# Where a routed expert layer puts its block results: scattered to token rows as blocks finish, against gathered by token at the end

## The chip, the cores and the metric

The kernel runs on one core of one Trainium2 chip. A core has TensorE (PE, matrix products; its weight loads are shown as PEld), VectorE (DVE), ScalarE (ACT), GpSimd (POOL) and SyncE (SP, which here only issues DMAs), and 16 DMA engines that they share. The metric is the device time of one execution in microseconds, the median of several runs.

## The reference

The input x is 8 sequences of 512 tokens with 256 features, in float32. The layer is an attention half and a routed expert half, each with a residual.

```python
x = x + attention(layernorm(x), W_K, W_Q, W_V, W_O)   # 16 heads of 64, causal mask, softmax
t = layernorm(x).reshape(-1, 256)
gates = softmax(t @ gate_w)                    # 8 experts
topk_g, topk_i = top_k(gates, 2)
tok_w = topk_g.sum(-1)                         # one weight per token
sel = one_hot_any(topk_i)                      # the two experts of a token
h = gelu(einsum('nd,edh->enh', t, w1) + b1)    # 256 -> 128, exact gelu
y = einsum('enh,ehd->end', h, w2) + b2         # 128 -> 256
x = x + einsum('end,ne,n->nd', y, sel, tok_w)
```

## The kernel before

**Number format.** Most products are made from two short-format parts of each float32 operand (`r` names them, high and low), in three products: high by high, high by low, low by high (`split_product`, its matmuls at L1276). ScalarE makes the high part by a copy, VectorE or POOL the low part by a subtraction. A transpose and a few other products take float32 as it is.

**Attention stage.** A loop over 8 sequences and 16 heads each. Every engine has its own program for a head; the heads of one engine follow in order, and semaphores tie them together. Around the products of a head TensorE places "units" of other work: values (v0, v1), output projections (o0, o1), transposes of the next input (xnt) and of the expert input (mxt), and routing logits. POOL divides the probabilities (L479, four instructions per head), and DVE makes the row maxima (L884) and low parts. `SENT_IN` says beside which head POOL sends which rows.

**Routing.** The expert half of the first six sequences (NS = 6) is sparse. For each, VectorE computes for every token its two experts and its place in each expert's region of the DRAM tensor `grouped_x`, and POOL writes the rows there with eight indirect DMAs (L493: 4 tiles of 128 tokens, 2 choices each, beside heads 3, 4 and 5 of a later sequence). When all are there, VectorE builds tables (`block_tables`, in six parts beside heads 6 to 11 of the last sequence): which rows and which expert each of 31 blocks of 256 rows has; its parts 4 and 5 (L1085 to L1096) turn the places into row numbers of `grouped_y`. SyncE then writes zeros behind each region's end (L373, L377). The last two sequences (ND = 2) are not routed: all 8 experts are computed for them.

**Block stage** (31 blocks; L725 to L735 on ScalarE, L1170 and L1176 on VectorE, L538 to L555 on POOL, L1461 to L1483 on TensorE). For block j SyncE loads 256 rows (L389), TensorE transposes them, ScalarE and VectorE split them into two parts, POOL copies the expert's first-layer weights and bias (`block_weights`), TensorE makes the first layer in six products (`block_up`), ScalarE applies gelu and makes the high part, POOL the low part (`hidden_lo`), TensorE makes the second layer (`block_down`: for each of two halves a bias product and three others), VectorE copies the result out, and SyncE stores it to `grouped_y` (L395). TensorE's order is transposes of j+2, first layer of j+1, second layer of j. Routing work of the seventh sequence stands beside some blocks (GATES_BESIDE and the like).

**Dense stage.** For two sequences and 8 experts each: first layer of expert n, a mask product, second layer of n-1. VectorE applies the mask (L1248) and makes the low part (L1257). Beside it POOL gathers, for each of the six sparse sequences, the two result rows of every token with eight indirect DMAs (L575), once all blocks are stored. VectorE adds the two and then weight times sum to x (`combine`, L1212 and L1216) beside the steps that `COMBINE_AT` names, five of the six sequences; the sixth is combined tile by tile after the last dense result (L1236, then L1225 and L1227). SyncE stores each sequence of y.

## Time and profile before

| | |
|---|---|
| median of 3 runs | 1067.16 us (1067.01 to 1067.59) |
| the profiled execution | 1066.16 us, of which its span 1064.2 us |
| granted TensorE clock, mean | 0.992 of full speed |
| PE busy | 1009.7 us, 95% |
| DVE, ACT, POOL busy | 714.9 us (67%), 781.1 us (73%), 448.0 us (42%) |
| chain that ended last | PE 71%, DVE 10%, POOL 7%, ACT 5%, issue 3%, DMA 2% |
| POOL by tenths, last five of 40 slices | 3 6 6 7 5 |
| PE by tenths, last five of 40 slices | 9 9 8 8 3 |

Busy time is the time in which an engine has an instruction in work; the span is from the first to the last instruction. The chain follows the last instruction back to what released it, step by step, so its shares say whose work the end waited for. A slice is a fortieth of the span, 26.6 us. Times in the views below are us from the start of the span; "idle before" in square brackets names the wait ahead of an instruction and what ended it. Instructions of one engine that follow each other closely overlap a little, so a duration can be longer than the distance to the next start.

### The profile page before, as it was taken

Reading aid. Unit: us, or ns where it says so; the run is one execution under the profiler, and the core shown is the slowest. Engines: PE = TensorE matmul, PEld = TensorE weight load, DVE = VectorE, ACT = ScalarE, POOL = GpSimd, SP = SyncE. Lnnn points to the kernel's source line nnn. Section 1 sums busy time; section 2 is a strip of 40 time slices with the busy share of each in tenths; the row PEclk is TensorE's granted clock in tenths of the full one; section 3 lists DMA queues with packets and bytes.
Section 4 is the critical chain, followed back from the end, with each engine's and each line's share of the span. In section 5 each row is a group of like instructions: output and inputs, shape, how many; then the busy total and the mean of one; then the engine's idle time right before and its main releaser. Section 6 shows DMA issues by size and latency. Waiting matters only on the chain.

```text
span 1064.2 us, 19796 instructions
## 1 busy us (share of the span) xinstructions
PE 1009.7 (95%) x6414; PEld 803.0 (75%) x6414; DVE 714.9 (67%) x2211; ACT 781.1 (73%) x1991; POOL 448.0 (42%) x753
## 2 busy tenths in 40 slices
PE   7999999999999999999999999999999998999883
PEld 4778787777777777778777777777877776899772
DVE  5766656667666767776766676676667687566665
ACT  5887868787787788777877686868687877676531
POOL 3332323332633363225432443335333536566675
PEclk9999999999999999999999999999999999999997
DMA  6511111111211122112111221112111246376355
GB/s 217 159 41 41 40 41 40 41 41 41 80 41 40 41 66 54 26 36 70 51 41 40 61 60 41 41 36 65 41 40 41 80 137 191 100 228 213 105 178 154
DMA packets 41941, 82.36 MB, mean 77 GB/s; under 512 B 5680, under 2 KB 21872, under 8 KB 41840
## 3 DMA queue, kind: packets, MB, share of 16 engines
q1 hardware_dynamic: 37232, 68.51, 22.6%
q0 software_dynamic: 4608, 12.59, 3.8%
q8 instruction: 53, 0.87, 0.3%
q14 instruction: 48, 0.39, 0.1%
HBM read 24.95 MB, written 22.54 MB: 45 GB/s over the span
## 4 chain that ended last, share of the span: by engine, by line
PE 71%; DVE 10%; POOL 7%; ACT 5%; issue 3%; DMA 2%; SPq 0%; POOLq 0%; DVEq 0%; ACTq 0%
PE kq_bank L1276 16%; PE aux_bank L1276 15%; PE z_bank L1361 11%; PE sc_bank L1329 11%; PE pt_bank L1343 10%; POOL v_sb L575 4%; DVE s_sb L884 3%; ACT pt_sb L641 2%; PE pt_bank L1483 2%; DVE q_stk L873 2%; ACT s_sb L629 2%; POOL s_sb L479 2%; PE sc_bank L1461 1%; PE aux_bank L1372 1%; PE aux_bank L1305 1%
## 5 line engine op out<-in xcount | busy, mean ns | idle before, releaser
L479 POOL TENSOR_SCALAR s_sb<-s_sb,row_inv 128x512 f32<-128x512 f32 x504 | 261.3, 535 | 513.1 <-DVE row_inv L893 511.8
L629 ACT ACTIVATE s_sb<-s_sb,neg_max 128x512 f32<-128x512 f32 (+3 forms) x512 | 282.0, 554 | 16.7 <-DVE neg_max L884 11.0
L884 DVE CUSTOM_DVE_ANT_0 s_sb<-sc_bank,mask 128x512 f32<-128x512 f32 (+3 forms) x512 | 220.2, 486 | 83.5 <-PE sc_bank L1329 83.2
L641 ACT ACTIVATE pt_sb<-pt_bank 128x512 f32<-128x512 f32 (+1 forms) x384 | 198.5, 517 | 53.7 <-PE pt_bank L1343 52.2
L1276 PE MATMUL kq_bank<-xnT,w_split 128*128 128x512 f32 x786 | 210.8, 403 | 4.2 <-DVE k_dup L863 3.2
L1343 PE MATMUL pt_bank<-ident,s_sb 128*128 128x128 f32 x1280 | 188.0, 278 | 17.3 <-ACT pt_sb L641 11.1
L1329 PEld LDWEIGHTS sc_bank<-k_dup,q_stk 128*128 128x128 f32 x1024 | 171.7, 189 | 23.4 <-issue 2.6
L1276 PEld LDWEIGHTS kq_bank<-xnT,w_split 128*128 128x128 f32 x786 | 138.7, 188 | 53.1 <-issue 13.0
L1329 PE MATMUL sc_bank<-k_dup,q_stk 128*128 128x512 f32 (+3 forms) x1024 | 177.2, 316 | 0.5 <-DMA k_dup<-k_dup 0.4
L1343 PEld LDWEIGHTS pt_bank<-ident,s_sb 128*128 128x128 f32 x1280 | 139.4, 141 | 37.8 <-issue 23.5
L1361 PE MATMUL z_bank<-pt_sb,v_sb 128*64 128x512 f32 (+3 forms) x1024 | 166.5, 446 | 1.1 <-DVE zT L905 0.7
L622 ACT ACTIVATE q_stk<-kq_bank 64x512 fp32r<-64x512 f32 x126 | 74.6, 592 | 72.5 <-PE kq_bank L1276 71.8
L893 DVE RECIPROCAL row_inv<-row_sum 128x2 f32<-128x2 f32 x256 | 41.8, 165 | 106.1 <-ACT s_sb L629 102.2
L1361 PEld LDWEIGHTS z_bank<-pt_sb,v_sb 128*64 128x64 f32 x1024 | 61.9, 136 | 55.5 <-issue 45.4
L1276 PE MATMUL aux_bank<-w_split,xnT 128*128 128x512 f32 x372 | 102.1, 409 | 0.3 <-ACT v_sb L605 0.3
L1276 PEld LDWEIGHTS aux_bank<-w_split,zT 128*128 128x128 f32 x744 | 90.8, 191 | 12.2 <-issue 12.2
L629 ACT ACTIVATION_READ_ACCUMULATOR s_sb<-s_sb,neg_max 128x1 f32 x512 | 97.9, 191 | 0.0
L1276 PE MATMUL aux_bank<-w_split,zT 128*128 128x256 f32 x744 | 96.8, 286 | 0.0
L863 DVE TENSOR_TENSOR k_dup<-kq_bank,k_dup 64x512 fp32r<-64x512 f32 x128 | 87.8, 686 | 1.5 <-ACT k_dup L615 0.6
L873 DVE TENSOR_TENSOR q_stk<-kq_bank,q_stk 64x512 fp32r<-64x512 f32 x126 | 86.8, 689 | 2.9
L615 ACT ACTIVATE k_dup<-kq_bank 64x512 fp32r<-64x512 f32 x128 | 75.8, 592 | 12.8 <-PE kq_bank L1276 11.7
L1276 PEld LDWEIGHTS aux_bank<-w_split,xnT 128*128 128x128 f32 x372 | 65.1, 188 | 22.5 <-issue 5.8
(197 smaller groups left out, 1092.3 us busy)
## 6 DMA issues: line engine op xcount, KB each, us to landing
k_dup<-k_dup SPq DMA_DIRECT2D x128, 256.0 KB
xnT<-grouped_x SPq DMA_DIRECT2D x31, 256.0 KB, 3.0
grouped_y<-pt_sb SPq DMA_DIRECT2D x31, 256.0 KB, 2.6
x_sb<-x SPq DMA_DIRECT2D x8, 512.0 KB, 7.1
y<-x_sb SPq DMA_DIRECT2D x7, 512.0 KB, 3.5
v_sb<-w SPq DMA_DIRECT2D x8, 256.0 KB, 3.6
grouped_x<-mask SPq DMA_DIRECT2D x8, 256.0 KB, 2.9
grouped_x<-mask SPq DMA_DIRECT2D x1, 1792.0 KB, 8.3
```

The source lines that it names most:

```text
L479: last = pool.tensor_scalar(s, s, row_inv[:, head % 2, t:t + 1], 1.0, ALU.mult, ALU.mult)
L615: last = act.activation(k_dup[r, pair % 2, head, 0, :], kq_bank[r, :], ACT.Copy)
L622: last = act.activation(q_stk[r, pair % 2, head, :], q_bank[pair][r, :], ACT.Copy)
L629: act.activation(s, s, ACT.Exp, bias=neg_max[:, head % 2, t:t + 1], scale=-1.0, accum_out=row_sum[:, head % 2, t:t + 1]).then_inc(exp_done, 1)
L641: act.activation(pt_sb[:, pair % 2, head % 2, at:at + width], pt_bank[n % 2][:, 0:width], ACT.Copy)\
L863: last = dve.tensor_tensor(k_dup[r, pair % 2, head, 1, :], kq_bank[r, :], k_dup[r, pair % 2, head, 0, :].bitcast(F32), ALU.subtract)
L873: last = dve.tensor_tensor(q_stk[o, pair % 2, head, :], q_bank[pair][r, :], q_stk[r, pair % 2, head, :].bitcast(F32), ALU.subtract)
L884: dve.tensor_tensor_reduce(out=s_sb[:, head % 2, S_AT[t]:S_AT[t] + n], in0=sc_bank[unit][:, at:at + n], in1=mask[:, SEQ - n:SEQ], scale=-S ...
L1276: last = pe.matmul(out_ap, s, v, start=(n == 0), stop=(n == len(terms) - 1))
L1329: last = pe.matmul(sc_bank[unit][:, at:at + n], q_stk[:, pair % 2, head % 2, t * P:(t + 1) * P], k_dup[:, pair % 2, head % 2, part, 0:n], ...
L1343: last = pe.transpose(pt_bank[n % 2][:, at:at + P], s_sb[:, head % 2, col:col + P], ident[:, :])
L1361: last = pe.matmul(z_bank[64 * head:64 * head + 64, j * P:SEQ], v_sb[:, j, f:f + DH], pt_sb[:, pair % 2, head, PT_AT[j]:PT_AT[j] + n], sta ...
```

## The change

- **Where results go.** Each row of `grouped_x` becomes 257 wide; its last element is a row number in the new tensor `token_y`, put there by an iota into `xn` ahead of the first and the fifth scatter of a sequence. The order of the eight scatters changes (first choices first; 4, 2 and 2 of them beside heads 3, 4 and 5). Rows of padding get spare row numbers: SyncE writes those of the fixed spare region early (7 DMAs) and those behind each region's end in the loop that writes the zeros (8 more DMAs). Each block's load becomes two DMAs: the rows and their 256 row numbers.
- **Block results.** POOL scatters each block's two halves to their tokens' rows with two indirect DMAs (`block_scatter`), with 10 output buffers instead of 4; SyncE's stores of blocks and POOL's 48 gathers go. When all scatters have landed SyncE loads each sparse sequence's two sets of rows in two plain DMAs (`load_results`). All six combines stand beside dense steps; the tile-by-tile one goes. The parts of the tables that turned places into row numbers go; three small operations take their place.
- **First layer.** In the block stage it is made in full precision from the weights as they are, in two products instead of six. The weights are loaded a second time (`load_w1_again`).
- **Who does what.** The copy of weights moves from POOL to ScalarE (bias read in place), which drops the high part of the block's input; VectorE's subtraction becomes a plain copy (`xg_copy`); the hidden low part moves from POOL to VectorE. Some units beside blocks move by two blocks, the reciprocal root from block 8 to block 5.

```diff
...
-    NXG = NYG = 4
-    TAB, TAB_ALL = 21, 30
-    xs = nc.dram_tensor("grouped_x", [NROWS, D], F32, kind="Internal").ap()
-    ys = nc.dram_tensor("grouped_y", [NBLK * GB, D], F32, kind="Internal").ap()
+    NXG, NYG, NROUTE = 4, 10, 14
+    TAB, TAB_ALL = 21, 24
+    xs = nc.dram_tensor("grouped_x", [NROWS, D + 1], F32, kind="Internal").ap()
+    ys = nc.dram_tensor("token_y", [2 * NS * SEQ + (2 * NE - 1) * GB, D], F32, kind="Internal").ap()
...
-        xn = sb("xn", [P, NT, D])
+        xn = sb("xn", [P, NT, D + 1])
...
-        xgT = [[k_dup[:, 1, i, r, :] for r in range(2)] for i in range(2)]
+        xgT = [s_sb[:, i, SEQ:2 * SEQ] for i in range(2)]
         hg_parts = [[q_stk[:, 1, i, r * GB:(r + 1) * GB] for r in range(2)] for i in range(2)]
-        w1_now = [q_stk[:, 0, i, :] for i in range(2)]
+        w1_now = [s_sb[:, i, 2 * SEQ:2 * SEQ + NC * CAP] for i in range(2)]
...
-        yg = [done_pt[:, 2 * GB + i * 2 * D:2 * GB + (i + 1) * 2 * D] for i in range(NYG)]
+        yg = ([done_pt[:, 2 * GB + i * 2 * D:2 * GB + (i + 1) * 2 * D] for i in range(4)]
+              + [v_sb[:, t, SEQ:2 * SEQ] for t in range(NT)] + [pt_sb[:, 1, r, SEQ:2 * SEQ] for r in range(2)])
...
-        STATS_BESIDE, RSQRT_IN, NORM_IN, MXT_IN, LOGITS_BESIDE = (5, 6, 7), 8, (11, 12, 13, 14), (17, 19), 22
+        STATS_BESIDE, RSQRT_IN, NORM_IN, MXT_IN, LOGITS_BESIDE = (5, 6, 7), 5, (13, 14, 15, 16), (19, 21), 24
...
-        COMBINE_AT = {(0, 4): 0, (0, 7): 1, (1, 2): 2, (1, 5): 3, (1, 7): 4}
-        TABLES_IN = (6, 7, 8, 9, 10, 11)
+        COMBINE_AT = {(0, 6): 0, (0, 7): 1, (1, 1): 2, (1, 3): 3, (1, 4): 4, (1, 6): 5}
+        TABLES_IN = (6, 7, 8, 9, 10)
...
-        SENT = list(itertools.product(range(NT), range(2)))
-        SENT_IN = {3: SENT[0:3], 4: SENT[3:6], 5: SENT[6:8]}
+        SENT = [(t, k) for k in range(2) for t in range(NT)]
+        SENT_IN = {3: SENT[0:4], 4: SENT[4:6], 5: SENT[6:8]}
...
+            sp.wait_ge(pad_set, 1)
+            for i in range(NE - 1):
+                at = NE * REGION + i * GB
+                sp.dma_start(xs[at:at + GB, D:D + 1].rearrange("(s p) d -> p s d", p=P),
+                             free_route[:, 2 * i:2 * i + 2].unsqueeze(2), allow_slow_non_contiguous=True).then_inc(d_pad, 16)
...
+                sp.dma_start(xs[bass.ds(end, GB), D:D + 1].rearrange("(s p) d -> p s d", p=P),
+                             pad_route[:, 2 * e:2 * e + 2].unsqueeze(2), allow_slow_non_contiguous=True)\
+                  .then_inc(d_pad, 16)
...
-                sp.dma_start(xg[j % NXG], xs[bass.ds(row, GB), :].rearrange("(p s) d -> p (s d)", s=2))\
-                  .then_inc(d_xg[j % NXG], 16)
-            def store_block(j):
-                sp.wait_ge(yg_ready, j + 1)
-                sp.dma_start(ys[j * GB:(j + 1) * GB, :].rearrange("(p s) d -> p (s d)", s=2), yg[j % NYG])\
-                  .then_inc(d_yg[j % NYG], 16)
+                sp.dma_start(xg[j % NXG].rearrange("p (s d) -> p s d", s=2),
+                             xs[bass.ds(row, GB), 0:D].rearrange("(p s) d -> p s d", s=2)).then_inc(d_xg[j % NXG], 16)
+                if j >= NROUTE:
+                    old = j - NROUTE
+                    sp.wait_ge(d_yg[old % NYG], 32 * (old // NYG + 1))
+                sp.dma_start(route[:, j % NROUTE, :].bitcast(F32).unsqueeze(2),
+                             xs[bass.ds(row, GB), D:D + 1].rearrange("(p s) d -> p s d", s=2),
+                             allow_slow_non_contiguous=True).then_inc(d_xg[j % NXG], 16)
+            def load_w1_again(parts):
+                for a in parts:
+                    sp.wait_ge(w2_lo, a + 1)
+                    for i in range(2):
+                        sp.dma_start(w1_raw[:, a, i * NC * CAP:(i + 1) * NC * CAP].rearrange("p (c h) -> p c h", c=NC),
+                                     w1[a + 4 * i].rearrange("(c p) h -> p c h", p=P)).then_inc(d_w1_raw, 16)
...
             for j in range(NXG):
                 load_block(j)
+            load_w1_again((0, 1))
             sp.wait_ge(zero_set, 1)
             for t in range(NT):
                 sp.dma_start(b2_raw[32 * t:32 * t + NE, :], b2).then_inc(d_b2, 16)
+            load_w1_again((2, 3))
...
+            for j in range(NXG, NBLK):
+                load_block(j)
...
+            def load_results(r):
+                need(sp, got_used, r - 1)
+                for k in range(2):
+                    at = (k * NS + r) * SEQ
+                    sp.dma_start(got[r % 2][:, k * NT * D:(k + 1) * NT * D].rearrange("p (t d) -> p t d", t=NT),
+                                 ys[at:at + SEQ, :].rearrange("(t p) d -> p t d", p=P)).then_inc(d_got[r % 2], 16)
+            for i in range(NYG):
+                sp.wait_ge(d_yg[i], 32 * len(range(i, NBLK, NYG)))
+            load_results(0)
+            load_results(1)
+            for r in range(NS):
+                sp.wait_ge(got_used, r + 1)
+                if r + 2 < NS:
+                    load_results(r + 2)
+                store_result(r)
...
+                    if t == 0:
+                        need(pool, d_scatter, 16 * NT * (2 * r + k))
+                        pool.iota(xn[:, :, D:D + 1].bitcast(I32), [[P, NT], [0, 1]], base=(k * NS + r) * SEQ,
+                                  channel_multiplier=1).then_inc(route_set, 1)
+                        pool.wait_ge(route_set, 2 * r + k + 1)
...
-            def block_weights(j):
-                e = pool.value_load(tab_exp[0:1, j:j + 1], min_val=0, max_val=NE - 1)
-                if j == 0:
-                    pool.wait_ge(sc_ready, 3 * (NH * NB - 2))
-                    pool.wait_ge(w1_lo, 4)
-                need(pool, hg_up, j - 1)
-                need(pool, hg_ready, j - 1)
-                pool.tensor_copy(b1_now[:, j % 2:j % 2 + 1], b1_sb[:, bass.ds(e, 1)])
-                pool.tensor_copy(w1_now[j % 2].rearrange("p (r n) -> p r n", r=2),
-                                 w1_both[:, :, bass.ds(e * (NC * CAP), NC * CAP)]).then_inc(w1_copied, 1)
-            def hidden_lo(j):
-                pool.wait_ge(hg_hi, j + 1)
-                pool.tensor_tensor(hg_parts[j % 2][1], hg[j % 2], hg_parts[j % 2][0].bitcast(F32), ALU.subtract)\
-                    .then_inc(hg_lo, 1)
+            def block_scatter(j):
+                pool.wait_ge(yg_ready, j + 1)
+                pool.wait_ge(d_xg[j % NXG], 32 * (j // NXG + 1))
+                for i in range(2):
+                    pool.indirect_dma_start(ys, bass.IndirectOffsetOnAxis(ap=route[:, j % NROUTE, i:i + 1], axis=0),
+                                            yg[j % NYG][:, i * D:(i + 1) * D], None).then_inc(d_yg[j % NYG], 16)
...
-            def gather(r):
-                need(pool, got_used, r - 1)
-                for t in range(NT):
-                    for k in range(2):
-                        at = (k * NT + t) * D
-                        pool.indirect_dma_start(got[r % 2][:, at:at + D], None, ys,
-                                                bass.IndirectOffsetOnAxis(ap=index[:, r, t, k:k + 1], axis=0))\
-                            .then_inc(d_last[t] if r == NS - 1 else d_got[r % 2], 16)
...
+            def block_weights(j):
+                slots.append(act.value_load(tab_slot[0:1, j:j + 1], min_val=0, max_val=weight_slot(NE - 1)))
+                if j < 2:
+                    act.wait_ge(pt_ready, 3 * (NH * NB - 1 + j))
+                    act.wait_ge(d_w1_raw, 16 * NE)
                 need(act, hg_up, j - 1)
-                act.activation(xgT[j % 2][0], xgT_bank[j % 2][:, :], ACT.Copy).then_inc(xgT_hi, 1)
+                act.activation(w1_now[j % 2], v_flat[:, bass.ds(slots[j] * (NC * CAP), NC * CAP)], ACT.Copy)\
+                   .then_inc(w1_copied, 1)
...
             pt_copy(last_head, 1)
-            xg_hi(0)
+            act.wait_ge(tab_step, TAB_ALL)
+            block_weights(0)
             pt_copy(last_head, 2)
-            xg_hi(1)
             use_gelu()
+            block_weights(1)
...
+            def xg_copy(j):
+                if j < 2:
+                    dve.wait_ge(pt_ready, 3 * (NH * NB - 1 + j))
+                dve.wait_ge(xgT_ready, j + 1)
+                need(dve, hg_up, j - 1)
+                dve.tensor_copy(xgT[j % 2], xgT_bank[j % 2][:, :]).then_inc(xgT_copied, 1)
+            def hidden_lo(j):
+                dve.wait_ge(hg_hi, j + 1)
+                dve.tensor_tensor(hg_parts[j % 2][1], hg[j % 2], hg_parts[j % 2][0].bitcast(F32), ALU.subtract)\
+                   .then_inc(hg_lo, 1)
...
-                split_product(hg_bank[j % 2],
-                              [([w1_now[j % 2][:, (r * NC + c) * CAP:(r * NC + c + 1) * CAP] for r in range(2)],
-                                [xgT[j % 2][r][:, c * GB:(c + 1) * GB] for r in range(2)]) for c in range(NC)])\
-                    .then_inc(hg_up, 1)
+                for c in range(NC):
+                    last = pe.matmul(hg_bank[j % 2], w1_now[j % 2][:, c * CAP:(c + 1) * CAP],
+                                     xgT[j % 2][:, c * GB:(c + 1) * GB], start=(c == 0), stop=(c == NC - 1))
+                last.then_inc(hg_up, 1)
...
```

## Rows read from the trace of the kernel before

**Rows 1.** Timeline of the end, TensorE and VectorE: start us, length us, engine, line, operation
```profile
1045.71 1.70 PE L1564 MATMUL sc_bank<-w_split,k_dup 128*128 128x256 f32 x12 [0.30 <-DVE k_dup L1257]
...
1047.66 1.23 DVE L1212 TENSOR_TENSOR v_sb<-v_sb 128x1024 f32<-128x1024 f32 x1 [2.00 <-DMA v_sb<-grouped_y,index]
...
1050.51 1.65 DVE L1236 SCALAR_TENSOR_TENSOR x_sb<-sc_bank,tok_w,x_sb 128x256 f32<-128x256 f32 x4
...
1059.61 0.48 DVE L1227 SCALAR_TENSOR_TENSOR x_sb<-v_sb,tok_w,x_sb 128x256 f32<-128x256 f32 x1
```

**Rows 2.** POOL's gathers of block results (L575): duration ns min/median/max; time to landing
```profile
L575 POOL DMA_INDIRECT v_sb<-grouped_y,index x48: 942/946/1696, 992.7 to 1055.1; - x48
...
DMA to landing us min/median/max: 2.7/3.0/5.3
```

**Rows 3.** Timeline of the dense stage, starts of three products and of the first combine
```profile
1004.55 1.55 PE L1276 MATMUL pt_bank<-xnT,w_split 128*128 128x512 f32 x6
...
1005.81 1.22 DVE L1212 TENSOR_TENSOR v_sb<-v_sb 128x1024 f32<-128x1024 f32 x1
...
1007.60 1.55 PE L1276 MATMUL kq_bank<-xnT,w_split 128*128 128x512 f32 x6
...
1012.31 0.86 PE L1276 MATMUL pt_bank<-xnT,w_split 128*128 128x512 f32 x3
```

**Rows 4.** Timeline of the block stage, TensorE
```profile
936.64 0.96 PE L1276 MATMUL sc_bank<-k_dup,q_stk 128*128 128x256 f32 x6
937.43 0.28 PE L1480 MATMUL pt_bank<-w_split,earlier 128*128 128x256 f32 x1
...
937.90 0.28 PE L1480 MATMUL pt_bank<-w_split,earlier 128*128 128x256 f32 x1
...
942.63 0.59 PE L1276 MATMUL sc_bank<-k_dup,q_stk 128*128 128x256 f32 x3 [1.36 <-DVE k_dup L1170]
```

**Rows 5.** Timeline of the start, TensorE's warm-up products in full precision
```profile
19.40 2.74 PE L1390 MATMUL sc_bank<-mask,ident 128*128 128x512 f32 x6
```

**Rows 6.** Timeline of the block stage, VectorE
```profile
925.07 0.68 DVE L1176 COPY pt_sb<-pt_bank 128x512 f32<-128x512 f32 x1
925.67 0.41 DVE L965 TENSOR_TENSOR xn<-gate 128x256 f32<-128x256 f32 x1
```

**Rows 7.** Busy time by stretch: stretch, length, then busy us (instructions) of each engine
```profile
872.00:888.00 16.00, 13.79 (x93) 10.85 (x92) 14.41 (x38) 11.21 (x29) 5.66 (x9) 1.00 0.83 268
...
920.00:943.00 23.00, 21.55 (x177) 20.79 (x176) 19.52 (x41) 14.86 (x32) 14.14 (x28) 1.00 0.66 211
```

**Rows 8.** Timeline of VectorE late in the last sequence: the table work that goes
```profile
877.84 0.81 DVE L1092 TENSOR_TENSOR xn<-xn 128x336 f32<-128x336 f32 x1
...
879.47 1.18 DVE L1096 CAST index<-xn 128x48 uint32<-128x48 f32 x1
```

**Rows 9.** Timeline of SyncE's DMA issues in the last heads
```profile
873.42 11.49 SPq L377 DMA_DIRECT2D grouped_x<-mask  x8
...
905.26 1.36 SPq L405 DMA_DIRECT2D xn<-b  x4
```

**Rows 10.** DMA from 25 to 26 us: packets; queue, packets, MB, share of 16 engines
```profile
DMA packets 318, 0.08 MB, mean 84 GB/s; under 512 B 243, under 2 KB 318, under 8 KB 318
...
q1 hardware_dynamic: 318, 0.08, 35.2%
```

**Rows 11.** Timeline of POOL around the scatters of one sequence
```profile
492.58 0.97 POOL L493 DMA_INDIRECT grouped_x<-xn,index  x1 [0.30 <-issue]
495.74 2.14 POOL L479 TENSOR_SCALAR s_sb<-s_sb,row_inv 128x512 f32<-128x512 f32 x4 [2.18 <-DVE row_inv L893]
```

**Rows 12.** Timeline of ScalarE after the last head
```profile
910.00 0.41 ACT L641 ACTIVATE pt_sb<-pt_bank 128x256 f32<-128x256 f32 x1
```

**Rows 13.** DMA issues of the page: KB each, median us to landing
```profile
y<-x_sb SPq DMA_DIRECT2D x7, 512.0 KB, 3.5
```

**Rows 14.** VectorE's output copies of the blocks (L1176): duration ns, first and last start
```profile
L1176 DVE COPY pt_sb<-pt_bank x31: 675/692/694, 920.8 to 989.1; 128x512 f32<-128x512 f32 x31
```

More of the change, by code:

```diff
@@ L286, in build_layer @@
         d_got = [sem(f"d_got{i}") for i in range(2)]
-        d_last = [sem(f"d_last{t}") for t in range(NT)]
         got_sum, got_used = sem("got_sum"), sem("got_used")
@@ L1049, in block_tables @@
                 over, ahead, past = room(320, NE, most), room(448, NE, NE), room(512, NBLK, NE)
-                start, shift, jump = room(32, NE), room(96, NE), room(0, NE - 1)
-                row, move = room(320, NS * NT * 2), room(384, NS * NT * 2)
-                beyond = room(512, NS * NT * 2, NE - 1)
-                where = index[:, :, :, :].rearrange("p b t k -> p (b t k)")
                 if part == 0:
@@ L1084, in block_tables @@
                 if part == 4:
[L1085 to L1096 removed]
+                    link(dve.tensor_scalar(past[:, :, 1], owner, 3.5, -15.0, ALU.is_gt, ALU.mult))
+                    link(dve.scalar_tensor_tensor(passed, owner, 4.0, past[:, :, 1], ALU.mult, ALU.add))
+                    link(dve.tensor_copy(tab_slot, passed))
             dve.wait_ge(d_x0, 16)
@@ L1568, in _ @@
             pe.wait_ge(hg_ready, NBLK)
+            pe.wait_ge(w1_lo, 4)
             pe.wait_ge(pick_ready, 1)
```

140 lines of the change are left out of this document (56 added, 84 removed).

## The prediction

> **What bounds the kernel now.** I read the page for the engines, the chain of waits that ended last, and then the timelines of the stages it crosses. The time has four stages on one path: 128 attention heads to about 905 us, a change-over to 920, 31 expert blocks to 989, and 16 dense expert steps for the last two sequences, with a tail. In the attention and block stages TensorE sets the pace: it is busy in nine tenths of nearly every slice of the page, with a block in about 2.1 us. In the tail it does not. Its last product begins at 1045.71 and ends at 1047.41 [rows 1]. VectorE then waits 2.00 us for gathered rows, combines a sequence, adds the dense result from 1050.51 to 1052.16, and ends only at 1060.09 [rows 1]. What it waits for is POOL's queue: 48 gathers of 0.946 us (median), 992.7 to 1055.1, so one per (1055.1 - 992.7) / 47 = 1.33 us, and 3.0 us from issue to landing [rows 2]. None of the 48 can begin before all blocks are stored.
>
> **The change, part by part.** All is summed against the profiled execution, 1066.16 us: span 1064.20 and 1.96 around it. The median of three runs is 1067.16, so 1.0 more is added at the end.
>
> *Tail.* The gathers go; the sequences come back in plain loads that SyncE issues, and all six combines stand inside the dense steps. After TensorE's last product only the dense result (1.65) and its store remain. The store path is today's: from VectorE's end at 1060.09 to the span's end, 4.11. So after the last product come 0.1 + 1.65 + 4.11 = 5.9 instead of 1064.20 - 1047.41 = 16.8: **-10.9**.
>
> *Dense steps.* Four combines lie inside them now and six will. A step without one takes 1007.60 - 1004.55 = 3.05, the one behind a combine 1012.31 - 1007.60 = 4.71 [rows 3], so a combine costs TensorE 1.66: two more, **+3.3**. Where two follow each other the slack that absorbs a part may be gone. Bounds 2.5 and 5.
>
> *First layer of a block.* Six short-format products per block become two in full precision, which TensorE runs as two instructions each. The six cost 937.43 - 936.64 = 0.79 start to start, their columns 0.71: four products as wide in the second layer start 937.90 - 937.43 = 0.47 apart from the next four, 0.118 each [rows 4]. Six full-precision instructions of 512 columns took 2.74 [rows 5]; with the last one's 0.67 counted once they are 0.42 apart, thus 0.21 for 256 columns, and four make 0.85. That is +0.14 per block on the engine that sets the pace; 29 of the 31 lie between the first and the last output: **+4.1** (0 if weight loads now set the pace of the six, 6 if the fill is dearer).
>
> *VectorE in the blocks.* It keeps the copy out of the transposes (as wide as the subtraction it replaces) and the output copy, and takes the subtraction of hidden low parts from POOL. Durations overlap: a 0.68 copy was followed after 0.60, and a 128x256 operation took 0.41 [rows 6]. So 0.6 + 0.4 + 0.6 = 1.6 of 2.25 per block. But blocks 1 to 8 also carry routing and statistics. VectorE was busy 19.52 from 920 to 943 [rows 7]; 21 copies and subtractions at 0.60 are 12.6, so the rest, but for one 0.6, is 6.3. So 8 x 1.6 + 6.3 = 19.1 against 8 x 2.25 = 18.0; a good part of the 1.1 goes into slack: **+0.7** (0 to 2.5). ScalarE changes a 0.60 copy for a 128x256 one and stays below its limit.
>
> *POOL off the block path.* The 1.36 for which TensorE stood at 942.63 [rows 4] falls behind POOL's 1.04 power and the late weight copy; with weights on ScalarE it goes, as do the two waits of the last blocks for POOL's subtraction (0.73 there, 0.4 on VectorE): **-1.9** (-2.2 to 0).
>
> *Tables.* In the last sequence five operations on VectorE become three, and four more from 877.84 to 880.65, 2.8, go [rows 8]; they stand ahead of a normalisation that TensorE needs. TensorE was busy 13.79 of 16 there [rows 7], so at most 2.2 comes back, and a little more in the next head. Against it stand SyncE's queue and the new pads: eight more DMAs of 0.4 in the loop that ran 873.42 to 884.91 [rows 9], so it ends near 888.1. The last duplication and w2's loads stand behind it, and on these head 126 and ScalarE wait. I leave **-1.0** (-2.6 to +4).
>
> *Four-byte rows.* Routes and pads move 256 runs of 4 bytes per DMA. The nearest row are the 32-byte runs of the gate weights: in 25 to 26 us 318 packets, 243 small, held 35.2% of 16 engines, 5.6 engine-us [rows 10]; had the other 75 cost nothing, a small one would be 23 ns. A route of 16 such per engine is 0.37 us: hidden, since four loads are in flight. A write of 4 bytes to DRAM has no row; at twice the 23 ns the 8 x 16 = 128 pad packets per engine would be 5.9 us ahead of the last duplication, the upper bound above. The seven early ones stand ahead of the duplication for head 4, in a queue that is nearly idle after the loads of x: nothing, or 1.5. The Trainium skill, page "DMA: Bandwidth & Descriptors", section "Specifications", asks for at least 512 bytes and says that shorter transfers do a read-modify-write, which speaks against this part; the small packets of this trace don't show that penalty, but they are reads of DRAM, and no row has a 4-byte write.
>
> *Scatters in the heads.* Four sends stand behind head 3's division instead of three. The third went out at 492.58 and took 1.27 with its gap; the next division began at 495.74 after a wait of 2.18 [rows 11]. A fourth and a small index fill of 0.3 end at 495.4: nothing, up to 0.4 x 6 if they slip.
>
> *Change-over.* ScalarE now waits for the second load of w1 ahead of its last probability copy, which ran at 910.00 [rows 12] and on which the last head's output and the projection depend. SyncE can issue the last four of these loads behind b2's, from 906.62 [rows 9], until about 908.1; with 2.3 to land (an estimate: 512 KB take 3.5 [rows 13], and these are 128) they are there at 910.4, then 0.42 of weight copy: **+1.2** (0.3 to 4).
>
> *Block results.* POOL sends two scatters per block, 0.97 + 0.30 each [rows 11], or 2.54 per block against TensorE's 2.25. It lags, with ten output buffers to absorb it. The first output copy was at 920.8 and the last of 31 at 989.1 [rows 14]; the first moves to some 921.9. POOL sends six blocks by about 937, waits for the statistics to 941, and then 25 x 2.54 = 63.5 bring it to 1004.6; +3.0 to land, +5.5 for two loads of 512 KB (3.5 for the first [rows 13], some 2 more behind it): 1013.1. Today's first combine begins at 1005.81, behind dense step 4 [rows 3]; behind step 6, with none ahead of it, it would stand two steps later, 1011.9, and with the shift of the sum below 1015.0. **0**, with 1.9 to spare. SyncE's loads of later blocks and VectorE's output copies wait for scatters 14 and 10 blocks back, and by these times those have landed.
>
> Shift of the dense start: -1.0 + 1.2 + 4.1 + 0.7 - 1.9 = **+3.1**. Span: 1064.2 + 3.1 + 3.3 - 10.9 = **1059.7**, execution 1061.7, median **1062.7**.
>
> **The rivals.**
> - *POOL's scatters end too late* (slower). The gathers took up to 1.696 where most took 0.946 [rows 2], and the long ones lie over VectorE's sums of two SBUF operands. With the hidden subtraction on VectorE there is such an operation in each block. If it holds POOL up by its 0.4 once per block, the scatters end 10.5 later, the first combine waits 8.6, and VectorE, being in order, holds the dense steps: 1071.3. It decides from 1.9 / 25 = 0.08 per block. For it: the long rows. Against: most gathers beside such operations were 0.946. The Trainium skill, page "SBUF — State Buffer", section "Who interferes with whom", says that a VectorE operation with two SBUF inputs contends with POOL's reads, and infers that descriptor generation is not stalled by it; by that this rival falls and the sum stays.
> - *Small DMAs and the change-over cost their upper bounds* (no change). The last pads at 46 ns per packet hold back the last duplication and w2, 3 more instead of -1.0, and w1's second load lands late: about 1067.
> - *VectorE sets the block pace* (slower). If its three tasks with their waits exceed 2.25 by 0.2 in every block, 6 more: 1069.
> - *The cover holds better*: the tables bring 2.2, the change-over costs 0.3, no VectorE stall: 1062.7 - 1.2 - 0.9 - 0.7 = 1059.9; with cheaper products down to 1057.
>
> **How the numbers follow.** Forecast 42%, better case 18%, no-change case 15%, late scatters 13%, VectorE pace 12%. A measurement here tells a change of 0.2%, 2.1 us, from none. Faster is the first two, 0.60; same 0.15; slower 0.25. The range runs from between the better case's two values to the late scatters, 1058.0 to 1071.3.
>
> **What would show it.** In the profile after: no indirect work on POOL beyond about 1006 and its rows near 0.97; the last VectorE row the dense result, with some 4 us behind it; block periods near 2.25, the products of the first layer near 0.85; no wait of VectorE for the loads in front of a combine; the last heads' division and duplication without a new wait; the projection some 1 us later relative to the last head. The forecast fails if the first combine waits, if block periods reach 2.4, or if ScalarE stands several us for w1 in the change-over.

## The result, and the profile after

The kernel after the change takes 1065.16 us at the median of 20 runs (1063.68 to 1067.65) against 1067.09 of 20 runs of the kernel before: a ratio of 0.9982, 95% interval 0.9975 to 0.9989. It is faster by 1.9 us where 4.5 were forecast. The profiled execution took 1065.12 with a span of 1063.4, 0.8 less than before, where 4.5 less was forecast. By stage, from the timelines of both kernels:

| stretch | before | after | measured | forecast |
|---|---|---|---|---|
| up to the first output product of a block | 919.63 | 926.52 | +6.9 | +0.2 |
| from there to the first dense product | 69.23 | 71.07 | +1.8 | +2.9 |
| from there to the end of TensorE's last product | 58.55 | 61.47 | +2.9 | +3.3 |
| from there to the end of the span | 16.8 | 4.3 | -12.5 | -10.9 |

The end, timeline of the kernel after, answering to [rows 1]: start us, length us, engine, line, operation, and in brackets the idle time before it and what ended it.

```profile
1057.37 1.69 PE L1580 MATMUL sc_bank<-w_split,k_dup 128*128 128x256 f32 x12 [2.09 <-DVE k_dup L1274]
1059.10 1.66 DVE L1253 SCALAR_TENSOR_TENSOR x_sb<-sc_bank,tok_w,x_sb 128x256 f32<-128x256 f32 x4 [1.78 <-PE sc_bank L1580]
1060.00 1.16 SPq L474 DMA_DIRECT2D y<-x_sb  x2
```

The tail is as forecast but for the last store, which took 2.6 us from VectorE's end at 1060.76 to the end of the span instead of 4.1. Two rows on the block results, POOL's scatters (duration ns min/median/max, first and last start) and VectorE's first combine, answer to [rows 2, 3]:

```profile
L597 POOL DMA_INDIRECT token_y<-pt_sb,route x38: 959/963/1342, 928.6 to 1010.9; - x38
L597 POOL DMA_INDIRECT token_y<-v_sb,route x24: 959/963/1381, 939.0 to 1003.1; - x24
...
DMA to landing us min/median/max: 2.4/2.7/3.8
```
```profile
1021.51 1.22 DVE L1241 TENSOR_TENSOR v_sb<-v_sb 128x1024 f32<-128x1024 f32 x1 [0.81 <-DMA v_sb<-token_y]
```

The scatters kept to 0.96 + 0.30 though VectorE now subtracts in every block, and began and ended some 7 us later, as the blocks did; the first combine waited 0.81, which is one of the signs of a failed forecast that the prediction names. The block stage on TensorE, two neighbouring blocks of each kernel (2.26 is also the median of all periods after, 2.11 before), before and then after, start to start of the first layer's products:

```profile
949.19 0.95 PE L1276 MATMUL kq_bank<-k_dup,q_stk 128*128 128x256 f32 x6
...
951.29 0.96 PE L1276 MATMUL sc_bank<-k_dup,q_stk 128*128 128x256 f32 x6
```
```profile
946.50 1.03 PE L1486 MATMUL kq_bank<-s_sb 128*128 128x256 f32 x4
...
948.76 1.03 PE L1486 MATMUL sc_bank<-s_sb 128*128 128x256 f32 x4
```

2.10 became 2.26, so +0.16 per block where +0.14 was forecast. What was lost against the forecast lies ahead of the blocks. Timeline of the kernel after, SyncE's DMA issues in the last heads, answering to [rows 9], then TensorE:

```profile
888.96 0.37 SPq L400 DMA_DIRECT2D grouped_x<-mask  x1
889.51 0.37 SPq L402 DMA_DIRECT2D grouped_x<-gate_raw  x1
890.92 0.37 SPq L400 DMA_DIRECT2D grouped_x<-mask  x1
891.47 0.37 SPq L402 DMA_DIRECT2D grouped_x<-gate_raw  x1
891.95 1.14 SPq L359 DMA_DIRECT2D k_dup<-k_dup  x2
893.14 2.86 SPq L408 DMA_DIRECT2D v_sb<-w  x4
...
904.84 2.14 SPq L429 DMA_DIRECT2D v_sb<-w  x4
```
```profile
887.24 1.38 PE L1345 MATMUL sc_bank<-k_dup,q_stk 128*128 128x512 f32 x8
...
896.58 2.58 PE L1345 MATMUL sc_bank<-k_dup,q_stk 128*128 128x512 f32 x8 [4.81 <-issue]
...
907.59 2.51 PE L1345 MATMUL sc_bank<-k_dup,q_stk 128*128 128x512 f32 x8
```

These are the score products of heads 125, 126 and 127; before they began at 888.79, 893.36 and 901.03. The lighter tables did bring head 125 forward, by 1.55. But the pad loop ended at 891.84 (before: 884.91 [rows 9]), the copy of the last pair's K left at 891.95 instead of 887.27, and TensorE stood 4.81 ahead of head 126. The profile names no releaser for that wait (`issue`); that it is the wait for this copy is read from the times. In the run below with the pitch alone, where the profile has the landings, the copy's second half was issued at 890.7 and took 3.9 at most, thus to 894.6, and head 126 began at 894.74. ScalarE waited 7.00 for w2, whose loads leave behind the copy. From head 127 to the first output product it is 18.9 against 18.6: the change-over cost 0.3. So the question for the runs: what in SyncE's queue costs 5 to 7 us?

### The profile page after: what moved, and what is told of

It reads as the page before. It is cut to its first block, busy times and chain, and to the rows that moved or that the text cites. A ratio compares the mean times of both kernels' runs of the same rounds, so it can differ in the third digit from the quotient of the medians.

```text
span 1063.4 us, 19753 instructions
## 1 busy us (share of the span) xinstructions
PE 1018.3 (96%) x6352; PEld 805.4 (76%) x6352; DVE 719.8 (68%) x2233; ACT 775.9 (73%) x1991; POOL 417.5 (39%) x688
## 4 chain that ended last, share of the span: by engine, by line
PE 69%; DVE 11%; ACT 5%; POOL 5%; issue 5%; DMA 2%; SPq 2%; POOLq 0%; DVEq 0%; ACTq 0%
PE aux_bank L1292 15%; PE kq_bank L1292 15%; PE sc_bank L1345 12%; PE z_bank L1377 11%; PE pt_bank L1359 11%; POOL token_y L597 4%; DVE s_sb L914 3%; ACT pt_sb L664 2%; DVE q_stk L903 2%; ACT s_sb L652 1%; POOL s_sb L525 1%; PE aux_bank L1388 1%; PE aux_bank L1321 1%; DVE x_sb L1245 1%; PE sc_bank L1406 1%
```

## The experiments

### One more DMA in the pad loop of the kernel before

```diff
 sp.dma_start(xs[bass.ds(end, GB), :]..., zeros...)
+sp.dma_start(side[bass.ds(end, GB), D:D + 1]..., zeros[:, 2 * e:2 * e + 2]...)   # first run: 256 runs of 4 bytes
+sp.dma_start(side[bass.ds(end, 1), 0:GB], zeros[0:1, 0:GB])                      # second run instead: one run of 1 KB
```

> The kernel before with one thing added: in each of the eight passes of the pad loop a further DMA that writes 256 runs of four bytes from 128 partitions to column 256 of a spare tensor with rows of 257 floats, at the same run-time row; the block loads wait for them as well. Theory A (the four-byte runs, through SyncE's queue, delay the copy of the last pair's K): the loop grows from 13.7 to about 20 us, the copy leaves at about 892 instead of 887.3, the score products of head 127 start 4 to 6 us late, and the time is 1067.1 + 4 to 6 = 1071 to 1073. Theory B (the delay of the changed kernel came from elsewhere, its 257-float rows or its other traffic): the loop grows by no more than eight issues of 0.37 us, 3 us, which the wait for the tables in the heads partly hides, and the time is 1067 to 1068.

> As the run with the four-byte runs, but each of the eight added DMAs writes the same 1 KB as one contiguous row from one partition. It adds the same number of issues with one run in place of 256. Theory A1 (what costs is the number of runs): issues of 0.37 us, a loop of at most 17 us, and a time of 1067 to 1068.5. Theory A2 (what costs is one more DMA in SyncE's loop, whatever it carries): as the run with the four-byte runs, a loop near 20 us and 1071 to 1073.

Measured 1071.82 (ratio 1.0036, 1.0022 to 1.0051) and 1071.89 (1.0044, 1.0031 to 1.0058) against 1067.08: by the medians both lose 4.7 to 4.8 us, by the ratios 3.8 and 4.7, with intervals that overlap. SyncE's issues in the run with one run of 1 KB:

```profile
881.79 0.39 SPq L378 DMA_DIRECT2D grouped_x<-mask  x1
882.36 0.28 SPq L380 DMA_DIRECT2D side_rows<-mask  x1
883.89 0.38 SPq L378 DMA_DIRECT2D grouped_x<-mask  x1
...
891.14 1.14 SPq L347 DMA_DIRECT2D k_dup<-k_dup  x2
```

A pass takes 2.10 there and 1.97 with the four-byte runs (881.91 to 883.88). In the kernel before, the line of these DMAs has duration ns min/median/max and first and last start:

```profile
L377 SPq DMA_DIRECT2D grouped_x<-mask x8: 372/372/1693, 873.4 to 884.5; - x8
```

That is (884.5 - 873.4 - 1.3) / 7 = 1.40 a pass, with the first issue 1.3 longer than the rest. So a second DMA costs 0.57 to 0.70 a pass. The first two passes are longer still, with issues of up to 1.7 us. The copy of K leaves at 891.14 and 890.89, 3.6 to 3.9 later than before. Theory A2 stands: what costs is a DMA on SyncE in that place; against one run of 1 KB the four-byte runs cost nothing that can be seen.

### SyncE's order in the kernel after

Four runs move the eight pad routes. In the first they leave behind w2's loads; in the second behind the rows of blocks 0 to 3 and half of w1's second load; in the third also behind b2 and all of w1; the fourth is the third with the run-time rows kept in registers. From the second on the route loads of blocks 0 to 3 move too, behind b2's second copy, with semaphores of their own.

```diff
 for e in range(NE):
     end = sp.value_load(tab_end[0:1, e:e + 1], ...)
     sp.dma_start(xs[bass.ds(end, GB), 0:D]..., zeros...)
-    sp.dma_start(xs[bass.ds(end, GB), D:D + 1]..., pad_route...)
+    ends.append(end)                       # fourth run only
 duplicate(NPAIR * NB - 1)
 ...                                        # w2; rows of blocks 0 to 3; w1 again; b2
+for e in range(NE):
+    sp.dma_start(xs[bass.ds(ends[e], GB), D:D + 1]..., pad_route...)
+...                                        # b2's second copy, routes of blocks 0 to 3
```

> The changed kernel with the eight pad-route DMAs taken out of SyncE's pad loop and issued behind the second copy of the last pair's K and the four loads of w2, still ahead of the block loads. In the changed kernel's trace the loop runs from 871.99 to 891.84, 6.2 us longer than before, and the K copy of the last pair (891.95) is 4.7 us late. Theory A (the pad loop's queue is the cause of the late heads): the loop is back near 14 us, the copy leaves by 887.5, and the score products of heads 126 and 127 start near 893.5 and 901.5 instead of 896.58 and 907.59; the heads end about 5 us earlier. The block loads, now behind the routes, leave some 8 to 10 us later (905 instead of 896.8), and the second load of w1 with them (914 instead of 904.8): if that is hidden the time is 1065.1 - 5 = 1060; if the change-over is bound by w1's second load, the gain of the heads is given back there and the time stays at 1065. Theory B (the heads are late because of the lower granted clock or of the DMA traffic of the scatters, not of SyncE's order): heads 126 and 127 start as in the changed kernel, 896.6 and 907.6, within 1 us, and the time is 1065 or more.

> The changed kernel with the eight pad-route DMAs, and the route loads of blocks 0 to 3, moved behind all that somebody waits for: SyncE issues the zero rows, the copy of the last pair's K, the loads of w2, the rows of blocks 0 to 3, the first half of w1's second load, then the eight pad routes, then b2, the rest of w1, and the routes of blocks 0 to 3 with a semaphore of their own. Theory A (SyncE's order in the pad loop is the cause and nothing else is behind it): heads 126 and 127 start near 893.5 and 901.5, the second load of w1 starts near 900 instead of 904.8, the first block product comes some 6 us earlier (912.6 instead of 918.6), and the time is 1065.1 - 6 = 1059. Theory C (the change-over has a floor of its own: low halves on GpSimd, b2, the split of w1 on ScalarE): the heads gain 5 to 6 us but the first output product D(0) comes at most 2 us earlier than 926.6, and the time is 1063 to 1064. Theory B (lower clock, other traffic): no change, 1065.

> As the run with the pad routes behind, but with b2's loads and the second half of w1's second load ahead of the eight pad routes. In that run the last head began its score products at 902.46 (907.59 in the changed kernel), and ScalarE then stood 4.82 us for b2, which SyncE issued at 910.38 behind the routes: the gain of the heads was used up by a wait for SyncE again. Theory A (each loss in this stretch is a place in SyncE's queue, of which every DMA with a run-time row takes 0.5 to 1.2 us): ScalarE takes b2 and w1 by 909, the first block product comes near 913 instead of 918.6, the first product of the second layer near 921 instead of 926.5, and the time is 1065.1 - 5 = 1060. The rows and routes of block 4 and later leave at about 922, as in the run before, and must not hold the blocks back. Theory C (the change-over has a floor elsewhere, in GpSimd's low halves or the landing of w1): the first product of the second layer stays within 2 us of 926.5, and the time is 1063 or more.

> As the run with w1 first, and the eight run-time rows are kept in registers from the loop of the zero rows instead of being loaded a second time. The pass of the late loop took 1.16 us, of which 0.6 is loading and checking the register. Theory A: the late loop takes 8 x 0.55 = 4.4 us instead of 9, which is hidden if the run before hides it, so the same time within 0.5 us of that run (1060); if that run shows the first blocks waiting for SyncE (b2's second copy, routes of block 0), up to 4 us less than it. Theory A' (with the registers held, the first loop slows down): the copy of the last pair's K leaves later than 886.2 and the time rises by as much.

| routes leave | time | ratio to before | head 127 | first output product |
|---|---|---|---|---|
| in the loop (the change) | 1065.16 | 0.9982 | 907.59 | 926.52 |
| behind w2 | 1067.22 | 0.9999 (0.9990 to 1.0008) | 903.85 | 929.49 |
| behind half of w1 | 1065.99 | 0.9980 (0.9968 to 0.9991) | 902.46 | 926.76 |
| behind b2 and w1 | 1070.02 | 1.0029 (1.0019 to 1.0039) | 902.96 | 925.63 |
| the same, rows in registers | 1064.41 | 0.9981 (0.9972 to 0.9989) | 903.29 | 922.73 |

In each the loop is back at 14 us and the copy of K leaves at 885.2 to 886.2; head 127 begins 3.7 to 5.1 us earlier. In the first three what was gained is lost further down the same queue: ScalarE waits for b2, 5.60 in the first run and 4.82 in the second. Second run, ScalarE and SyncE:

```profile
913.06 0.42 ACT L626 ACTIVATE w_split<-xn 128x256 fp32r<-128x256 f32 x1 [4.82 <-DMA xn<-b]
```
```profile
901.52 8.81 SPq L446 DMA_DIRECT2D grouped_x<-gate_raw  x8
910.38 1.43 SPq L451 DMA_DIRECT2D xn<-b  x4
```

Third run, TensorE, at b2's second copy and at the rows of block 4, both queued behind the routes:

```profile
925.63 0.38 PE L1510 MATMUL pt_bank<-w_split,earlier 128*128 128x256 f32 x1 [2.43 <-DMA w_split<-w_split]
...
933.43 1.12 PE L1491 MATMUL sc_bank<-ident,xnT 128*128 128x128 f32 x4 [2.71 <-DMA xnT<-grouped_x]
```

Theory B is out, since the heads come early as soon as the loop is short, and so is theory C's floor: with the rows in registers, which makes the late loop 4.69 instead of 8.85, the first output product comes 3.8 us earlier than after the change. Yet the median lies no more than 0.8 below that of the change, less than the interval. So the queue is a cause but not the whole of it. ScalarE still waited 3.74 us for w2 in that run, though its loads left at 886.41, 2 us earlier than in the kernel before, where it waited 0.69. That led to the row pitch.

### The pitch of the grouped rows

The change widens the grouped rows in DRAM from 256 to 257 floats, 1028 bytes. In two runs of the kernel before, one execution each, the loop of zero rows writes to a spare tensor with rows 257 or 272 floats apart (the real zero rows follow later, so only the landings are read):

```diff
-sp.dma_start(xs[bass.ds(end, GB), :]..., zeros...)
+sp.dma_start(side[bass.ds(end, GB), 0:D]..., zeros...)   # side: [NROWS, D + 1], then [NROWS, D + 16]
```

> The kernel before, in which the nine DMAs of zero rows between the copies of the last two pairs' K write to a spare tensor whose rows are 257 floats apart; the real zero rows are written by a second, equal loop behind w2's loads, so the time means nothing (10 us or more above 1067) and only the stretch up to w2's loads is read. In the kernel before (rows 256 floats, 1024 bytes, apart) the eight DMAs landed in 2.9 us at the median and w2's loads behind them in 3.5; in the changed kernel with its pad routes taken out of that loop, 6.0 and 5.7. Theory P (the row pitch of 1028 bytes costs DMA time): about 6.0 and 5.5 here, and a DMA share near 1.00 from 870 to 888 us (before 0.79). Theory Q (the landings are longer because of the changed kernel's other traffic at that time, or where SyncE stands): 3 and 3.5, share 0.79.

> As the run with 257 floats, with rows 272 floats apart: 1088 bytes, a multiple of 64. Theory P1 (a row that begins at a multiple of 64 bytes is written as fast as before): landings of 2.9 and 3.5 us, DMA share 0.79. Theory P2 (it is the gap between rows, or that rows do not begin at multiples of 512 bytes): as the run with 257 floats, near 6.0 and 5.5.

The instructions of that line, 257 and then 272 floats apart:

```profile
L378 SPq DMA_DIRECT2D side_rows<-mask x8: 372/372/1681, 872.0 to 883.0; - x8
...
DMA to landing us min/median/max: 5.8/6.3/9.5
```
```profile
L378 SPq DMA_DIRECT2D side_rows<-mask x8: 372/372/1674, 871.8 to 882.9; - x8
...
DMA to landing us min/median/max: 2.6/3.1/7.5
```

In the kernel before, 256 apart, the median was 2.9. Rows 1088 bytes apart, which begin at multiples of 64, land as before; rows 1028 apart, which begin at multiples of 4, take twice as long. No run tried a pitch between these. Theory P1 stands for the zero rows. w2's loads behind them took 4.0 against 3.6, where 5.5 was forecast: in the changed kernel with its routes out of the loop they took 5.7, and these two runs do not show what makes up the rest. DMA share from 870 to 888 us: 1.06 against 0.87. The Trainium skill, page "DMA: Bandwidth & Descriptors", section "How a descriptor splits into AXI transactions", says that a transaction can read less than 256 bytes but must start at a 256-byte-aligned address, so that a descriptor that starts off one fetches bytes that it does not use. It speaks of reads. Carried over to these writes, rows 1088 apart, three of four of them off such a boundary, should be nearly as dear as rows 1028 apart. These two runs disagree with it carried over, and the measurement decides.

### Pitch and order, each alone and together

```diff
-xs = nc.dram_tensor("grouped_x", [NROWS, D + 1], ...)
+xs = nc.dram_tensor("grouped_x", [NROWS, D + 16], ...)
-xn = sb("xn", [P, NT, D + 1])
+xn = sb("xn", [P, NT, D + 16])             # nine small vectors, a constant and the counts share one buffer
```

The pitch alone is this edit on the changed kernel; the control has all of it except the first pair of lines. "Rows ahead" is the fourth order above with the rows of blocks 4 and 5 sent before b2's second copy and the pad routes.

> The run with the registers kept, in which the second layer began at 922.73 (926.52 in the changed kernel) but TensorE then waited 1.44 us for the rows of a block and 2.3 more for ScalarE behind it, as SyncE sent the rows of block 4 only at 924.41, behind pad routes and four route loads. Here the rows of blocks 4 and 5 leave ahead of b2's second copy and of the pad routes, which leave behind it. Theory A (SyncE's queue again): the wait of 1.44 goes, the second layer begins within 1 us of 922.7, and the time is 2 to 3 us below that of the run before, or 1061.5 to 1062.5 (a ratio of 0.996 to the kernel before). If the rest of the stage holds the time (POOL's scatters, which begin later than the second layer by the wait for routes, or the landings of x), the time stays at 1064.4.

> As the run with the rows ahead, with the grouped rows 272 floats apart instead of 257 (the scatters then write 1088 bytes a row; small vectors share one buffer to make room for it). Theory P1 (row starts at multiples of 64 bytes): zero rows land in about 3 us instead of 6, w2's loads in 3.5 instead of 5.7, ScalarE waits some 2 us less for w2 in the next-to-last head, block rows land in 3.3 instead of 4.4, and the time is 1 to 2 us lower than without it. Theory P2: no change within 0.5 us.

> The changed kernel with SyncE's order as it was and with the grouped rows 272 floats apart instead of 257 (small vectors share one buffer to make room). With the better order the same edit lowered the time from 1064.97 to 1058.89. Theory PQ (row pitch and SyncE's queue each cost their part and add up): zero rows land in about 3 us, w2's loads and block rows a microsecond sooner, but SyncE's loop still holds the copy of the last pair's K until about 890; the second layer begins 2 to 4 us earlier than 926.5 and the time is 1061 to 1063. Theory P alone (the row pitch is the whole loss, the long loop was its queue backing up): the loop falls to about 16 us, the second layer begins near 920 and the time is 1059 or less. Theory Q (the queue alone binds in this order): 1065, within 0.7.

> The control for the run with the pitch alone: the same shared buffer, the same wider tile of normalised rows on chip and the same extra fill of its last columns, but the grouped rows stay 257 floats apart in memory. If the pitch in memory is what counts, the time is that of the changed kernel, 1065.2 within 0.7; if the layout on chip is, it is that of the run with the pitch alone.

> The run with the registers kept, with the grouped rows 272 floats apart. It differs from the fastest run so far (1058.89) only in that the rows of blocks 4 and 5 leave behind the pad routes and the first four route loads, at about 919 instead of 906 to 909. If early rows matter only where DMAs are slow, the time is that of the fastest run within 0.7; if not, TensorE waits 1 to 3 us for block 4's rows and the time is 1060 to 1062.

| | rows 257 floats apart | rows 272 floats apart |
|---|---|---|
| order of the change | 1065.16, 0.9982; control 1064.48, 0.9985 (0.9976 to 0.9994) | 1062.91, 0.9972 (0.9961 to 0.9983) |
| rows in registers | 1064.41, 0.9981 (0.9972 to 0.9989) | **1057.97, 0.9934 (0.9921 to 0.9947)** |
| rows ahead | 1064.97, 0.9981 (0.9972 to 0.9990) | 1058.89, 0.9934 (0.9920 to 0.9948) |

The order alone brings nothing beyond the uncertainty, the pitch alone 1.6 over its control (the intervals overlap), and with the better order the pitch brings 6.1 and 6.4 by the medians, 5.0 by the ratios. These two have no control of their own: the edit on chip is part of them. In the first order it came to 0.7 (no difference by the intervals). Head 125, which begins ahead of both waits, came 1.4 earlier with it, and 0.9 and 2.2 earlier in the two lower rows. So 1 to 2 us of the 5 to 6 may belong to the edit on chip, and not the most of it. The two cures don't add up, and the traces show why: the copy of the last pair's K is issued behind the loop, and it lands behind the loop's rows. After the change it left at 891.95 and head 126 began 4.6 us later; in "rows ahead" it left at 885.58, but head 126 began 8.8 us later, at 894.42, with zero rows that took 6.8 to land ahead of it. Only with both cured does the head begin without a wait. TensorE in the pitch-alone run, in "rows ahead" and in that with the better pitch too, heads 126 and 127:

```profile
894.74 2.58 PE L1347 MATMUL sc_bank<-k_dup,q_stk 128*128 128x512 f32 x8 [4.62 <-issue]
...
904.84 1.85 PE L1347 MATMUL sc_bank<-k_dup,q_stk 128*128 128x512 f32 x8
```
```profile
894.42 1.47 PE L1365 MATMUL sc_bank<-k_dup,q_stk 128*128 128x512 f32 x8 [2.71 <-issue]
...
904.93 2.18 PE L1365 MATMUL sc_bank<-k_dup,q_stk 128*128 128x512 f32 x8
```
```profile
889.60 1.49 PE L1367 MATMUL sc_bank<-k_dup,q_stk 128*128 128x512 f32 x8
...
898.45 2.61 PE L1367 MATMUL sc_bank<-k_dup,q_stk 128*128 128x512 f32 x8
...
917.77 0.28 PE L1518 MATMUL pt_bank<-w_split,earlier 128*128 128x256 f32 x1
```

ScalarE's wait for w2, which stands in the same queue, goes the same way. In order: the kernel before, after the change, pitch alone, "rows ahead", and that with the better pitch:

```profile
894.90 1.06 ACT L589 ACTIVATE w_split<-v_sb 128x1024 fp32r<-128x1024 f32 x1 [0.69 <-DMA v_sb<-w]
...
899.96 1.06 ACT L612 ACTIVATE w_split<-v_sb 128x1024 fp32r<-128x1024 f32 x1 [7.00 <-DMA v_sb<-w]
...
898.15 1.06 ACT L614 ACTIVATE w_split<-v_sb 128x1024 fp32r<-128x1024 f32 x1 [6.85 <-DMA v_sb<-w]
...
896.95 1.06 ACT L632 ACTIVATE w_split<-v_sb 128x1024 fp32r<-128x1024 f32 x1 [4.06 <-DMA v_sb<-w]
...
891.18 1.06 ACT L634 ACTIVATE w_split<-v_sb 128x1024 fp32r<-128x1024 f32 x1 [0.44 <-DMA v_sb<-w]
```

Either cure leaves head 127 at 902.5 to 904.9; both take it to 898.1 to 898.5, and the first output product from 926.52 to 917.77 (917.92 with the registers). A rival for this gain is TensorE's clock. The granted clock from 888 to 904 and from 904 to 920 was 0.86 and 0.92 in "rows ahead", 0.79 and 1.00 with the better pitch: the same in sum, while the first output product came 5.9 earlier. So the clock does not explain the step between these two. w2's loads landed in 6.7 us at the median in the second run and in 3.8 in the third, the zero rows in 6.8 and 3.2. In the pitch-alone run the loop is as long as after the change (its K copy leaves at 890.18): the row pitch did not shorten it. Of theory PQ the numbers for that run came (1062.91, and 924.23 for the second layer), but not that the two add up: together they give more than their sum. The missing rows of block 4 cost nothing in the end. Sending them ahead was forecast to bring 2 to 3 us and brought none (1064.97 against 1064.41), and with the better pitch the run with the registers waited 1.78 for them (timeline, at 923.07) and is as fast as the one that sent them ahead.

### POOL's reciprocal root later

```diff
-STATS_BESIDE, RSQRT_IN = (5, 6, 7), 5
+STATS_BESIDE, RSQRT_IN = (5, 6, 7), 7      # on the run with the registers, rows 257 apart
```

> As the run with the registers kept, and GpSimd takes the reciprocal root for the last sequence behind the scatters of block 7 instead of block 5. In the changed kernel GpSimd stood from 943.8 to 945.8 for the statistics, its last scatter started at 1010.93, and the first combine waited 0.81 for its rows. If GpSimd's pace through the blocks is what the first combine waits for, the last scatter starts about 2 us earlier relative to the first product of the second layer, that wait is gone and the time is 0.8 lower than that of the run before. If the wait is that of the loads alone, or the dense stage absorbs it, the time is the same within 0.3.

1064.86 (0.9982, 0.9970 to 0.9993) against 1064.41: no gain. POOL's last scatter did come 1.7 us earlier, measured from the first output product, but the first combine's result came 24.27 us after the first dense product with the later root and 24.28 without it. The run with the registers already shows no wait of 0.81.

## Why the forecast was right in direction and wrong in size

- *Tail*, forecast -10.9, measured -12.5: the mechanism held; the last store was 1.5 quicker, and why stays open.
- *Dense steps*, +3.3 against +2.9; *first layer*, +0.14 per block against +0.16; *block stage in all*, +2.9 against +1.8, and TensorE waits for VectorE in the blocks once, for 0.6, which does not show VectorE at its limit. With 29 x 0.16 = 4.6 in the +1.8, the terms for VectorE and for POOL off the path came to -2.8 together where -1.2 was forecast. POOL's scatters were not held up: rows of 0.96 at the median beside VectorE's subtractions, 9 of 62 longer, up to 1.38. They ended late because the blocks did (last start 1010.93), and the first combine waited 0.81. The Trainium skill, page "SBUF — State Buffer", section "Who interferes with whom", infers that descriptor generation is not stalled by a VectorE operation with two SBUF inputs; by these rows the trace agrees.
- *Four-byte rows*: as forecast, their being short cost nothing that shows: 256 such runs cost what one run of 1 KB costs. The Trainium skill, page "DMA: Bandwidth & Descriptors", section "Specifications", says that transfers under 512 bytes do a read-modify-write; no cost of one shows here. But the no-change rival named the right place. The last pads did hold back the last duplication and w2, by more than its 3 us; only its price per packet was not the reason. The measured 1065.16 lies nearer its 1067 than the forecast's 1062.7.
- **The step that failed is Tables**: "eight more DMAs of 0.4 in the loop ..., so it ends near 888.1. ... I leave -1.0". The gain of the tables came (head 125 1.55 earlier). But the loop ended at 891.84, not 888.1. The eight DMAs were priced by their issue of 0.4; a pass grew from 1.40 to 1.96 (890.92 - 888.96), and the first two grew more, as issues there took up to 1.4. The bound of +4 was too low as well. It left out the row pitch: the sum has no term for zero rows that land more slowly (4.3 us at the median after the change, 2.9 before), with the last copy of K and w2 behind them. Tables and change-over had +0.2 in the sum and came to +6.9. The runs show that the queue and the pitch are the causes of the most of it: with both cured the changed kernel is at 0.9934, 6 to 7 us below what it is by the medians and 5 by the ratios, of which 1 to 2 may belong to the edit on chip. Neither alone gives it back, so the +6.9 can't be split between them. The lower granted clock was not tried by itself. After the change it was 0.86 from 888 to 904 and 0.82 from 904 to 920, before 0.89 and 1.00. From 904 to 908 it was 0.50, the lower of its two levels (1.2 against 2.4 GHz), after TensorE had been busy 0.00 of the 4 us from 892 and 2.04 of the 4 from 900. An estimate of the most that it adds is (0.03 + 0.18) x 16 = 3.4 us of the 6.9; it comes behind the waits, and in the two runs with both cures it was 1.00 again from 904 to 920.
- *Change-over*, +1.2 against 0.3, as the loads of w1 were hidden behind the late heads. With the heads on time the term comes out: in the run with the registers and the better pitch ScalarE waited 1.27 for w1, and head 127 to the first output product took 917.92 - 898.08 = 19.8 against 18.6.
- The sum: 1059.7 - 1.6 - 0.4 - 1.1 + 6.7 = 1063.3, against a span of 1063.4. The 1.0 added for the median was not needed. That the change came out faster at all is partly luck: tail, dense steps and blocks came out 3.1 better than forecast, and with them as forecast the span would have been 1059.7 + 6.7 = 1066.4, 2.2 longer than before.

## What to carry to other kernels

A queue that issues for everyone is a resource like an engine: price an added DMA by the whole pass of its loop and not by its issue (here 0.6 against 0.37), and look at everything behind it, down to the last user; moving it only moves the bill. Before a row in DRAM is widened by a word, ask where its neighbours then begin, and try a wider pitch: here 1088 bytes cured what 1028 cost. And when two cures each bring nothing, try both together: two waits may lie side by side.

## What was not expected of the hardware

- DMA writes of 1024-byte rows 1028 bytes apart landed in 6.3 us at the median, 1088 bytes apart in 3.1, 1024 apart in 2.9.
- A further DMA in a loop on SyncE with a run-time row cost 0.70 us per pass with one 1 KB run and 0.57 with 256 four-byte runs, where the issue shows as 0.28 and 0.37; both kernels lost 4.7 to 4.8 us by the medians.
- The control, in which only buffers on chip moved (the tile of normalised rows 272 instead of 257 floats wide, small vectors in one buffer), began head 125 at 885.80 instead of 887.24 and came out at 0.9985 against 0.9982, the same within the intervals. Which of its edits moved the heads stays open.
